# State space stage: silus, then exponentials, all states at once, the end block by block; spread products with 128 rows

**Profile.** How to read it: one execution, slowest core, us unless ns; L and a number is a source line. 1 busy time by engine, 2 the same in 40 slices (tenths; PEclk the granted TensorE clock), 3 DMA queues, 4 the chain that set the end, 5 groups by cost and what they waited for, 6 DMA issues and landing times.

```text
span 614.9 us, 11553 instructions; the slowest of 8 cores (607.4 to 614.9 us)
## 1 busy us (share of the span) xinstructions
PE 555.6 (90%) x4321; PEld 420.7 (68%) x4351; DVE 394.1 (64%) x745; ACT 382.8 (62%) x825; POOL 198.5 (32%) x250
## 2 busy tenths in 40 slices
PE   3779999999877988999999999999998998897997
PEld 2668888888733544677788888886654775455775
DVE  2687898989724454666777777663638694225564
ACT  4377877877733664677676656564734684237895
POOL 4344464656411331032233223335300157100222
PEclk9899999999979899999999999999969998699999
DMA  7400000000000000000000000101810000000000
GB/s 212 156 2 3 2 3 3 1 2 3 2 4 14 1 1 1 1 2 2 1 1 2 1 1 1 71 1 35 263 59 0 2 0 2 0 1 1 1 2 17
DMA packets 7392, 13.43 MB, mean 22 GB/s; under 512 B 4025, under 2 KB 5650, under 8 KB 6954
## 3 DMA queue, kind: packets, MB, share of 16 engines
q1 hardware_dynamic: 7338, 12.70, 6.9%
HBM read 12.17 MB, written 0.26 MB: 20 GB/s over the span
## 4 chain that ended last, share of the span: by engine, by line
PE 63%; issue 11%; POOL 9%; ACT 6%; DVE 6%; DMA 1%; SPq 1%; PEld 1%; PEldq 1%; DVEq 0%; POOLq 0%; ACTq 0%
PE ps L304 11%; PE ps L306 10%; PE ps L305 10%; PE ps L857 5%; POOL qm L2084 3%; POOL prob L2092 3%; PE ps L653 3%; PE ps L619 3%; PE ps L640 2%; PE ps L700 2%; PE ps L739 1%; POOL prob L2120 1%; PE ps L1053 1%; PE ps L630 1%; PE ps L731 1%
## 5 line engine op out<-in xcount | busy, mean ns | idle before, releaser
L2146 POOL TENSOR_SCALAR prob<-prob,rsum 128x128 f32<-128x128 f32 (+3 forms) x64 | 47.8, 748 | 135.3 <-DVE rsum L1435 135.3
L300 DVE TENSOR_TENSOR pTl<-ps,pTh 128x512 fp32r<-128x512 f32 (+2 forms) x96 | 50.3, 552 | 48.1 <-ACT pTh L1916 47.9
L1739 ACT ACTIVATE od<-ps 32x256 f32<-32x256 f32 x128 | 47.9, 374 | 32.4 <-PE ps L653 31.3
L1916 ACT ACTIVATE pTh<-ps 128x512 fp32r<-128x512 f32 (+2 forms) x96 | 43.6, 489 | 26.5 <-PE ps L857 25.3
L2092 POOL TENSOR_TENSOR prob<-prob,sum 128x512 f32<-128x512 f32 x32 | 34.4, 1075 | 69.8 <-DVE sum L1269 69.8
L1907 ACT ACTIVATE prob<-ps,nmax 128x128 f32<-128x128 f32 (+3 forms) x64 | 47.5, 742 | 8.4 <-DVE nmax L1428 8.0
L1428 DVE TENSOR_REDUCE nmax<-ps 128x1 f32<-128x128 f32 (+3 forms) x64 | 48.0, 749 | 0.2 <-PE ps L847 0.2
L300 DVE TENSOR_TENSOR moe_hl<-moe_h,moe_hh 128x512 fp32r<-128x512 f32 x48 | 35.1, 732 | 19.7 <-ACT moe_hh L1979 19.1
L857 PE MATMUL ps<-ident,prob 128*128 128x128 f32 x288 | 43.1, 277 | 0.9 <-POOL prob L2146 0.8
L653 PE MATMUL ps<-probT,vw 64*128 64x128 f32 x512 | 37.2, 284 | 4.0 <-ACT vw L1730 3.9
L619 PE MATMUL ps<-k,qm 64*64 64x64 f32 x1024 | 36.7, 221 | 4.4 <-POOL qm L2084 0.2
(11 more groups left out here) (330 smaller groups left out, 1453.3 us busy)
## 6 DMA issues: line engine op xcount, KB each, us to landing
moe_w<-in_moe_w SPq DMA_DIRECT2D x2, 2048.0 KB, 13.3
X<-in_x SPq DMA_DIRECT2D x4, 512.0 KB, 8.7
wqkvT<-in_wqkv SPq DMA_DIRECT2D x1, 1536.0 KB, 9.6
moe_w<-in_moe_w SPq DMA_DIRECT2D x2, 512.0 KB
wmaskf<-in_wmask SPq DMA_DIRECT2D x1, 768.0 KB, 6.7
cwb<-in_cwb SPq DMA_DIRECT2D x1, 640.0 KB
wproj<-in_wproj SPq DMA_DIRECT2D x1, 512.0 KB, 9.8
phi_low<-pg SPq DMA_DIRECT2D x4, 64.0 KB, 1.9
```

The lines of the kernel that those rows point to most:

```text
L300: return eng.tensor_tensor(dst, whole, high.bitcast(F32), ALU.subtract)
L1739: ins = act.activation(od[r, n % 2, :, :, :].rearrange("p h s q -> p s h q"), own, ACT.Copy)
L2146: pool.tensor_scalar(pr, pr, rsum2[:, s % 4:s % 4 + 1], 1.0, ALU.mult, ALU.mult).then_inc(nm_done, 1)
```

**Timings so far.**

| | before |
|---|---|
| median of 3 runs | 616.76 us (614.74 to 686.32) |
| profiled execution | 616.91 us, span 614.9 us on the slowest core |
| spans of the 8 cores | 607.4 to 614.9 us, mean granted clock 0.958 to 0.966 |
| busy: PE, DVE, ACT, POOL | 555.6, 394.1, 382.8, 198.5 us |
| chain of waits that ended last | PE 63%, issue 11%, POOL 9%, ACT 6%, DVE 6% |

**Task.**

```
xn = rmsnorm(layernorm(t), w)
z, xBC, dt = split(xn @ W_in)                       # 256, 256+32+32, 8 heads
xBC = silu(conv4(xBC) + conv_b);  x, B, C = split(xBC)
dt  = softplus(dt + dt_bias);     dA = exp(-dt * exp(A_log))
state = state * dA + (dt * x) outer B               # over 1024 tokens, 8 heads, 32 x 32
y   = state . C + Dp * x
y   = rmsnorm(y * silu(z), gnorm_w)
t   = t + y @ W_out.T
# mixture of experts: out += w_dense[:, e] * (gelu(t @ W1[e] + b1[e]) @ W2[e] + b2[e])
```

**Patch.** In the state space stage:

- PE makes all 8 convolutions and both gates, and only one segment sum, before the first own chunk goes further; ScalarE takes all silus before the exponentials of the sums and of the four chunks, and casts the second expert weights between the silus.
- `steps` moves from GpSimd to DVE; two of the seven state weighings move from GpSimd to DVE. GpSimd weighs the four own chunks first.
- Every chunk has its own buffers (`le` holds the steps, then their exponentials, then the decayed products).
- B and C are turned by themselves; the weighted C is turned for two chunks at a time, later, and copied with one instruction.
- The states of the three chunks are one group of products (`states_of_chunks`).
- Square sum, projection, root, inverse, spread and addition go chunk by chunk (`tail`, `spread`, `inverse`, `added`); five filler matmuls (`idle(5, 0)`) at the end of the stage are gone.

In the spreads: the transposed expert weights `wT` and the selector `sel` have 128 rows, of which all but 24 hold zeros, and the convolution's bias is spread by one product with 128 rows of which three hold its parts; GpSimd writes them, in place of three DMAs. The columns that give those zeros are set by a memset in `norm`.

Runs of three and more removed lines are left out of the diff, since they stand in the code above, and the indent is shortened.

```diff
-        ones3 = sb("ones3", [PARTS, P], BF16)
+        onesr = sb("onesr", [P, P], F32R)
...
-        sel = sb("sel", [PARTS * E, E, P], F32R)
+        sel = sb("sel", [P, E, P], F32R)
...
-    self.wp = sb(name + "_wp", [P, cl, PARTS, E], BF16, where=where)
-    self.wT = sb(name + "_wT", [PARTS * E, cl * P], F32R, where=where)
+    self.rows = sb(name + "_rows", [P, cl, P], BF16, where=where)
+    self.wp = self.rows[:, :, 0:PARTS * E].rearrange("p c (j e) -> p c j e", e=E)
+    self.wT = sb(name + "_wT", [P, cl * P], F32R, where=where)
...
-        au = sb("au", [P, 2, NH, P], where=sE)
-        le = sb("le", [P, 2, NH, P], where=sE)
+        le = sb("le", [P, OWN0, NH, P], where=sE)
         gm = sb("gm", [P, 2, P], where=sE)
...
+        ce = sb("ce", [P, OWN0, NH, DS], where=sE)
+        bcT = sb("bcT", [DS, 2, 2, P], where=sE)
         ceT = sb("ceT", [P, OWN0, 2, P], where=sE)
...
+        xw = sb("xw", [P, CL - 1, DI], where=sE)
+        xdt = sb("xdt", [P, OWN0, DI], where=sE)
+        xd = sb("xd", [P, OWN0, DI], where=sE)
...
+        LD_BANK, Y_BANK, TAIL_BANK = (6, 1, 6, 1), (6, 3, 6, 3), (1, 2, 7, 5)
...
             def turn_weights(m, t):
     for c in range(4 * t, 4 * t + 4):
-        mm = pe.transpose(ps[0:PARTS * E, 6 + t, :].bitcast(BF16)[:, c % 4 * P:(c % 4 + 1) * P],
-                          m.wp[:, c, :, :].rearrange("p j e -> p (j e)"), identb[:])
+        mm = pe.transpose(ps[:, 6 + t, :].bitcast(BF16)[:, c % 4 * P:(c % 4 + 1) * P], m.rows[:, c, :], identb[:])
...
-        pe.matmul(dst, ones3[:], cbr[:, 0:width], start=True, stop=False)
+        pe.matmul(dst, onesr[:], cbr[:, 0:width], start=True, stop=False)
...
     def segment_sums(j):
         pe.wait_ge(au_ready, j + 1)
-        wait(pe, le_out, j)
+        if j == 1:
+            pe.wait_ge(silu_ready, CL)
+        wait(pe, le_out, j - 1)
         for g in range(2):
-            mm = pe.matmul(ps[:, 6 + g, :], after[:], au[:, j % 2, 4 * g:4 * g + 4, :].rearrange("p h t -> p (h t)"),
+            mm = pe.matmul(ps[:, LD_BANK[j] + g, :], after[:], le[:, j, 4 * g:4 * g + 4, :].rearrange("p h t -> p (h t)"),
                            start=True, stop=True)
         mm.then_inc(ld_mm, 1)
...
     def state_of_half():
-        pe.wait_ge(xw_ready, OWN0)
+        pe.wait_ge(xwv_ready, 2)
+        pe.wait_ge(xw_ready, 2)
         for r in range(2):
             for i in range(OWN0):
                 for q in range(4):
...
                                    xw[:, i, h * HD:(h + 1) * HD], start=(i == 0), stop=(i == OWN0 - 1))
         mm.then_inc(ns_mm, 1)
...
+    def states_of_chunks():
+        pe.wait_ge(xw_ready, 5)
+        pe.wait_ge(le_out, 3)
+        for j in range(OWN0 - 1):
+            for r in range(2):
+                for q in range(4):
+                    h, at = 4 * r + q, (2 * j + r) * HD
+                    mm = pe.matmul(ps[q * DS:(q + 1) * DS, 7, at:at + HD], xs[:, OWN0 + j, DI:DI + DS],
+                                   xw[:, OWN0 + j, h * HD:(h + 1) * HD], start=True, stop=True)
         mm.then_inc(ns_mm, 1)
     def turns(j):
-        pe.wait_ge(ce_ready, j + 1)
+        pe.wait_ge(silu_ready, OWN0 + j + 1)
         wait(pe, tb_out, j)
...
+        for n in range(2):
+            mm = pe.transpose(ps[0:DS, 3, n * P:(n + 1) * P], xs[:, OWN0 + j, DI + n * DS:DI + (n + 1) * DS], ident[:])
         mm.then_inc(tb_mm, 1)
     def products(j):
         pe.wait_ge(tb_out, j + 1)
         wait(pe, gm_out, j)
-        pe.matmul(ps[:, 4, 0:P], bT[:, j % 2, :], cT[:, j % 2, :], start=True, stop=True).then_inc(gt_mm, 1)
+        pe.matmul(ps[:, 4, 0:P], bcT[:, j % 2, 0, :], bcT[:, j % 2, 1, :], start=True, stop=True).then_inc(gt_mm, 1)
+    def state_turns(pair):
+        pe.wait_ge(ce_ready, 2 * pair + 2)
+        if pair == 0:
+            pe.wait_ge(sz_out, 2)
+        else:
+            pe.wait_ge(gm_out, OWN0)
+        for m in range(2):
+            for r in range(2):
+                at = (2 * m + r) * P
+                mm = pe.transpose(ps[:, 5 - pair, at:at + P],
+                                  ce[:, 2 * pair + m, 4 * r:4 * r + 4, :].rearrange("p h n -> p (h n)"), ident[:])
+        mm.then_inc(ct_mm, 1)
     def outputs(j):
-        p = j % 2
-        pe.wait_ge(silu_ready, CL)
+        bank = Y_BANK[j]
         pe.wait_ge(xd_ready, j + 1)
         pe.wait_ge(m_ready, j + 1)
         pe.wait_ge(st_ready, j + 1)
-        pe.wait_ge(tb_out, j + 1)
+        pe.wait_ge(ct_out, j // 2 + 1)
+        if j == 0:
+            pe.wait_ge(le_out, 3)
+        if j == 1:
+            pe.wait_ge(tb_out, OWN0)
         wait(pe, y_out, j - 1)
         for r in range(2):
             cols = slice(r * P, (r + 1) * P)
-            pe.matmul(ps[:, 1 + p, cols], xd[:, p, cols], ident[:], start=True, stop=False)
+            pe.matmul(ps[:, bank, cols], xd[:, j, cols], ident[:], start=True, stop=False)
             for q in range(4):
                 h = 4 * r + q
-                pe.matmul(ps[q * HD:(q + 1) * HD, 1 + p, cols], xdt[:, p, h * HD:(h + 1) * HD], mm2[:, p, h, :],
+                pe.matmul(ps[q * HD:(q + 1) * HD, bank, cols], xdt[:, j, h * HD:(h + 1) * HD], le[:, j, h, :],
                           start=False, stop=False)
             for q in range(4):
                 rows = slice(q * DS, (q + 1) * DS)
-                mm = pe.matmul(ps[q * HD:(q + 1) * HD, 1 + p, cols], st[rows, j, r, :], ceT[rows, j, r, :],
+                mm = pe.matmul(ps[q * HD:(q + 1) * HD, bank, cols], st[rows, j, r, :], ceT[rows, j, r, :],
                                start=False, stop=True)
         mm.then_inc(yd_mm, 1)
-    def project(j):
+    def tail(j):
+        bank = TAIL_BANK[j]
         pe.wait_ge(y_out, j + 1)
-        pe.wait_ge(sz_out, 2)
+        pe.wait_ge(ysq_done, j + 1)
+        if j == 0:
+            pe.wait_ge(le_out, OWN0)
         x = slice(j * P, (j + 1) * P)
         for r in range(2):
...
+            pe.matmul(ps[:, bank, 2 * P:2 * P + 1], gsq[:, r, x], ones[:, 0:1], start=(r == 0), stop=(r == 1))
         for r in range(2):
...
+            mm = pe.matmul(ps[:, bank, 0:P], woutg[:, r, :], gy[:, r, x], start=(r == 0), stop=(r == 1))
+        mm.then_inc(tail_mm, 1)
+    def spread(j):
+        pe.wait_ge(yrs_ready, j + 1)
+        pe.wait_ge(tail_out, j + 1)
+        pe.matmul(ps[:, TAIL_BANK[j], P:2 * P], yrs[:, j:j + 1].broadcast_to([P, P]), ident[:], start=True, stop=True)\
+          .then_inc(ys_mm, 1)
+    for i in range(3):
         conv(i)
+    gate(0)
+    conv(3)
+    gate(1)
     decays()
+    conv(4)
+    conv(5)
     segment_sums(0)
...
     turns(0)
     conv(6)
     products(0)
     turns(1)
     conv(7)
     products(1)
+    turns(2)
     segment_sums(1)
-    state_of_chunk(0)
-    turns(2)
+    turns(3)
     products(2)
+    segment_sums(2)
+    state_of_half()
+    products(3)
+    segment_sums(3)
+    states_of_chunks()
+    state_turns(0)
     outputs(0)
...
+    state_turns(1)
     outputs(1)
...
+    tail(0)
     outputs(2)
-    project(1)
-    square_sums(1)
+    tail(1)
+    spread(0)
     outputs(3)
...
+    tail(2)
+    spread(1)
+    tail(3)
+    spread(2)
+    spread(3)
     end_stage(pe, k)
...
         for i in range(len(cols)):
             dve.wait_ge(std_done, base + i + 1)
             dve.reciprocal(rstd[:, i, :], nstd[:, i, :]).then_inc(rstd_ready, 1)
+        if moe:
+            dve.memset(moe.rows[:, :, PARTS * E:], 0.0)
         for i, x in enumerate(cols):
             dve.wait_ge(rb_mm, back + i + 1)
             dve.tensor_tensor(dst[:, x], dev[:, i, :], ps[:, 4 + i, :], ALU.mult).then_inc(xn_done, 1)
...
     dve.scalar_tensor_tensor(small["a"][:], small["dt"][:], -1.0,
                              ea[:].unsqueeze(1).broadcast_to([P, CL, NH]), ALU.mult, ALU.mult).then_inc(a_ready, 1)
+    def steps(j):
+        dve.tensor_tensor(le[:, j, :, :], upto[:].unsqueeze(1).broadcast_to([P, NH, P]),
+                          small["a"][:, OWN0 + j, :].unsqueeze(2).broadcast_to([P, NH, P]), ALU.mult).then_inc(au_ready, 1)
     def masked(j):
         dve.wait_ge(gt_mm, j + 1)
         wait(dve, m_ready, j - 1)
         dve.tensor_tensor(gm[:, j % 2, :], ps[:, 4, 0:P], upto[:], ALU.mult).then_inc(gm_out, 1)
     def decayed(j):
-        p = j % 2
         dve.wait_ge(le_out, j + 1)
         dve.wait_ge(gm_out, j + 1)
-        wait(dve, yd_mm, j - 1)
-        dve.tensor_tensor(mm2[:, p, :, :], le[:, p, :, :], gm[:, p, :].unsqueeze(1).broadcast_to([P, NH, P]),
+        dve.tensor_tensor(le[:, j, :, :], le[:, j, :, :], gm[:, j % 2, :].unsqueeze(1).broadcast_to([P, NH, P]),
                           ALU.mult).then_inc(m_ready, 1)
+    def weigh_state(i):
+        dve.tensor_tensor(xw[:, i, :].rearrange("p (h d) -> p h d", d=HD), xs[:, i, 0:DI].rearrange("p (h d) -> p h d", d=HD),
+                          small["wst"][:, i, :].unsqueeze(2).broadcast_to([P, NH, HD]), ALU.mult).then_inc(xwv_ready, 1)
     def advance(j):
-        dve.wait_ge(ns_mm, j + 2)
```

(181 more changed lines are left out.)

85 lines of the change are left out of this document (2 added, 83 removed).

**Predicted.** Work behind the last convolution was taken to bound the stage: 25 us at full clock, 12 us less. With 2 us gained ahead, minus about 4, 2 and under 1 us, net 7 to 8 us less: 608.5 us, range 602 to 615.

**Effect.** Change in run time: -2.9%.

| | before | after |
|---|---|---|
| median | 617.1 us (10 runs) | 598.32 us (9 runs) |
| ratio to before | | 0.9708, 95% interval 0.9689 to 0.9727 |
| profiled execution | 616.91 us, span 614.9 us | 600.65 us, span 598.9 us |
| busy PE, DVE, ACT, POOL | 555.6, 394.1, 382.8, 198.5 us | 541.0, 398.5, 379.5, 196.1 us |

The kernel is 18.8 us faster by the medians, and 2.9% by the ratio. The medians are over all runs and the ratio over the undisturbed ones alone; in the others some cores ran longer at a lower granted clock. The forecast was 608.5 us, with a range of 602 to 615 us.

A forecast was written before the change was run, and what follows sets the result against it.

The forecast's parts named there:

- The change acts on one stage: State space stage: the change acts only on its about 70 us, which end with the last DVE addition.
- zeroing the added columns in two norms costs under 1 us: In two norms: setting the added columns to zero was counted as a new cost of under 1 us.
- one sum of 12 us: Behind the last convolution: 37.0 us of waits and half clock would become 25 us of work, 12 us less.
- a stretch at half clock that stays: State space stage: some half clock would remain after the change, counted as a loss of 2 us.
- The part before the last convolution: State space stage: PE is nearly always busy there, so little can be won; about 2 us from one wait.
- the wait for the half's states: Ahead of the last convolution: the change takes this wait off the path, about 2 us gained.
- GpSimd's chain: State space stage: GpSimd weighs its own blocks, then runs seven operations in turn, about 4 us beyond PE's work.
- The other side: State space stage: clock held at 0.50 through outputs and tails, 12 us more, 619 us; slower by over 2%: chance 0.04.
- the long chain: Behind the last silu: exponential of the sums, weighing on GpSimd, states, outputs; feared to leave PE idle.

**Why the prediction was wrong.**

**The main cause of the 18.8 us.** Two parts of near equal weight, and the prediction priced only one of them as a gain. One is the rows of the spreads. A spread is the small product that copies the weight of one expert for each token to all partitions; it had 24 rows, and now has 128, of which 104 are zeros. With that alone, in the old kernel, the time fell from 617.19 to 606.11 us. The other is the new state space stage: with everything but those rows the time was 605.48 us. Each is about 11 us; together they give 18.8 us and not 22.8 us. About 1.8 us of that overlap can be placed in the traces: with the rows alone the old kernel also lost 1.1 us in the state space stage (38.4 to 37.3 us behind the start of the last convolution, mean of the cores) and 0.7 us in the norm behind it, and with the new stage the rows change neither of the two by over 0.1 us. The rest of the overlap is not placed.

**The step that failed: "The change acts on one stage", with "zeroing the added columns in two norms costs under 1 us".** That cost was all that the forecast said of the spreads, and no row stood behind it. They were 7 us (put back in the new kernel) to 11 us (alone in the old one) of gain. Two things are seen in the traces. First, a spread with 24 rows between matmuls with 128 costs 0.41 us: the three starts around it lie 1.10 us apart and not 0.69 us. There are 16 spreads in the first expert stage and 8 in the second; the second stage, at full clock in both kernels, went from 37.30 to 34.75 us between its first and its last weighting. With 64 rows the steps were those of 24 rows, with 96 those of 128, so it is a step between 64 and 96 rows that costs, and not each row. The Trainium skill, "TensorEngine Tiling (Array Packing)", Key Properties, says that "Changing tiling mode (not just tile) drains the TensorE", and its Available Configurations list tiles of 32, 64 and 128 rows. Read with that rule, 64 rows pay and 96 do not; the traces agree, at 0.41 us for going there and back.

Second, the clock in the first expert stage. With 24 rows the granted clock stood at 0.50 (the 1.2 GHz level) from 445 to 455 us on the slowest core, and it fell on all eight; with 128 rows it stood at 1.00 (2.4 GHz) from 440 to 465 us on all cores, in the old kernel and in the new one. In the old kernel PE was idle for about 1 us of the 5 us ahead of 445 us with either number of rows, so that idle time is not what sets the two apart. With 64 rows the clock fell on all cores too, but for a shorter time (0.88 and 0.91 from 436 to 444 and from 444 to 452 us on one core). Whether the clock follows the rows that are fed or the short steps around them was not told apart.

**The state space stage: the mechanism was right, the size too small.** The forecast was 8.3 us less, all of it there (its own terms add up to 7 to 8 us); it became 11.1 us shorter on the median core. From the second segment sum to the end of its last addition, the stretch that the forecast took as 37.0 us and put at 31 us, the slowest core of the kernel after took 27.8 us (507.56 to 535.33 us). In the old kernel PE waited 5.6 us for ScalarE's copies and then ran at a clock of 0.50. Behind the start of the last convolution the whole change brought 7.95 us (38.49 to 30.54 us). Filler matmuls in those waits of the old kernel, whose result nobody reads, brought 4.7 us there (to 33.77 us) with no other change. The fillers themselves made each of the two products behind them start 0.6 us later, so 4.7 us is the least that the clock was worth, and 3.25 us the most that is left for the rest. The forecast had put half clock and waits into one sum of 12 us, and kept 2 us for "a stretch at half clock that stays"; none stayed in the stage.

**The part before the last convolution** was forecast at 2 us, for the wait for the half's states alone, and measured at 3.15 us. In the trace that wait was 0.7 us, and the products behind it, another 0.7 us, now come later. What the forecast left out is the bias product, which went from 3 rows to 128: the three starts around it went from 0.70 to 0.41 us, and for the six that lie in this part that makes about 1.7 us, an estimate from these steps. So the 2 us were too much for the wait and too little for the part. None of these terms was run alone.

**GpSimd's chain** was forecast as 4 us beyond PE's work. It is real and smaller: the chain of waits goes through GpSimd from 510.87 to 516.46 us, but PE had other work for most of that time. It waited 0.32 us for the weighings and 0.89 us for the copy of the weighted C behind them. With the exponentials ahead of the fifth silu, GpSimd lost 1.3 us of waiting and the stretch 1.4 us. So "all silus first" is not what made the kernel faster: with that part undone it took 596.46 us against 598.32 us, and the intervals overlap.

**The other side.** The forecast feared that the long chain would hold the clock at 0.50 through the outputs and tails. It did not, in the stage; but in the norm right behind it, seven of eight cores fell to the low clock in the profile, and the stretch from the last addition to the first weighting grew from 22.29 to 24.79 us on the median core. With five filler matmuls back at the stage's end it took 22.34 us and the kernel 596.11 us. The prediction had no term for the norm. Its 2 us for half clock are near the 2.5 us that the norm lost, but that is chance.

**What to carry to other kernels.**

Before costing a product by its size, look at the starts of the matmuls around it: one with few rows between full ones can cost more than a full one with zeros in it, and it costs in every pass of the loop. Where a granted clock of 0.50 stands beside a PE that is busy all the time, look for small products in the stretch as well as for waits ahead of it: in the first expert stage the rows decided it, in the state space stage the waits did. When an order of work is changed in several ways at once, undo each part by itself: here one of them was worth nothing, and the rows that looked like a detail were worth 7 to 11 of 18.8 us.

**What the runs showed of the hardware.**

- A 24-row or a 64-row matmul with 512 columns between 128-row ones took 1.09 to 1.10 us over three starts, a 96-row or 128-row one 0.69 to 0.70 us.
- A 3-row bfloat16 matmul with 288 columns between 128-row ones took 0.70 us over three starts, a 128-row one in its place 0.41 us.
- With 24-row spreads the granted clock stood at 0.50 in a stretch in which PE was busy for 5.00 of 5.00 us. With 128 rows of mostly zeros it stayed at 1.00, behind an idle time of the same size (PE busy for 4.10 and for 3.93 of the 5 us ahead).
- 32 filler matmuls of 0.23 us, in two waits of PE of 2.8 us each, saved 4.9 us of the kernel's time, although they made PE start its next products 0.6 us later each time.
- A table load of ScalarE took 1.28 us, and the next activation began 0.01 us behind it. The Trainium skill, "ScalarE: Activation LUTs", What ACT_TABLE_LOAD costs, states about 1283 ns for the load, as the trace has it, and a drain of about 1380 ns beside it; with the exponentials ahead of the fifth silu, the exponential ended within 0.03 us of the load's start and the next silu began 1.29 us after that start, so no such drain stood there.
